# Single attention: one chain of GpSimd operations for the three norms of a round, and row pairs added on GpSimd instead of row sums on TensorE

## The diff under test

GpSimd now adds both pairs of rows (0 and 1, 2 and 3), TensorE's `combine` is gone, and VectorE adds the two pair sums to X one after the other, from SBUF. The mean and variance of the three norms that a round handles (sequences t + 2, t - 1 and t - 4) go to neighbouring columns of one tile, and one chain of four GpSimd operations (`roots`) does all three: the negated means, the variances plus eps, the power, and their product. It waits for the statistics of all three. The gate is multiplied into gamma once, ahead of the rounds. The orders of TensorE and ScalarE are new, and on VectorE `update` now comes after `last_stats`; it waits for the chain of its own round.

```diff
+        FIRST_ROOTS, LAST_ROOTS = -2, NB + 3
+        def roots_done(t):
+            return 4 * (t - FIRST_ROOTS) + 4
+        def norms_of(t):
+            return {i: t + o for i, o in enumerate((2, -1, -4)) if 0 <= t + o < NB}
...
-            def root1(s):
-                root(nc, pool, c, s, s_mv1, s_r1, 1e-5)
-            def pairs(s):
-                if s.n >= ALL_BY_PE:
-                    pool.wait_ge(s_got[s.n % 3], 16 * (s.n // 3) + 16)
-                    nc.gpsimd.tensor_tensor(got[:, s.n % 3, 0], got[:, s.n % 3, 0], got[:, s.n % 3, 1], ALU.add).then_inc(s_pair, 1)
-            def root2(s):
-                own = slice(s.p, s.p + 1)
-                pool.wait_ge(s_mv2, s.n + 1)
-                after(pool, s_xn, s.n - 1)
-                inverse_root(v2[:, own], r2[:, own], mv2[:, s.p, 1:2], 1e-6, s_r2, 3 * s.n)
-                pool.wait_ge(s_r2, 3 * s.n + 2)
-                nc.gpsimd.tensor_scalar(n2[:, own], mv2[:, s.p, 0:1], r2[:, own], -1.0, ALU.mult, ALU.mult).then_inc(s_r2, 1)
-            def root3(s):
-                own = slice(s.p, s.p + 1)
-                pool.wait_ge(s_mv3, s.n + 1)
-                after(pool, s_out, s.n - 1)
-                inverse_root(v3[:, own], r3[:, own], mv3[:, s.p, 1:2], 1e-6, s_r3, 3 * s.n)
-                pool.wait_ge(s_r3, 3 * s.n + 2)
-                nc.gpsimd.tensor_scalar(rg[:, own], r3[:, own], c.gates[:, gate:gate + 1], None, ALU.mult).then_inc(s_r3, 1)
-            each_round([(pairs, 3), (beta_rows, 1), (root1, 2), (root2, -1), (root3, -3)], LOW, HIGH)
...
+            def pairs(n):
+                pool.wait_ge(s_got[n % 3], 16 * (n // 3) + 16)
+                for j in (0, 2):
+                    nc.gpsimd.tensor_tensor(got[:, n % 3, j], got[:, n % 3, j], got[:, n % 3, j + 1], ALU.add).then_inc(s_pair, 1)
+            def roots(t):
+                norms, old = norms_of(t), norms_of(t - 2)
+                own, i = slice(min(norms), max(norms) + 1), t % 2
+                if 0 in norms:
+                    pool.wait_ge(s_mv1, norms[0] + 1)
+                if 1 in norms:
+                    pool.wait_ge(s_mv2, norms[1] + 1)
+                if 2 in norms:
+                    pool.wait_ge(s_mv3, norms[2] + 1)
+                if 0 in old:
+                    pool.wait_ge(s_hn, old[0] + 1)
+                if 1 in old:
+                    pool.wait_ge(s_xn, old[1] + 1)
+                if 2 in old:
+                    pool.wait_ge(s_out, old[2] + 1)
+                if t > FIRST_ROOTS:
+                    pool.wait_ge(s_root, roots_done(t - 1))
+                nc.gpsimd.tensor_scalar(minus[:, own], mvs[:, i, own, 0], -1.0, None, ALU.mult).then_inc(s_root, 1)
+                nc.gpsimd.tensor_tensor(var[:, own], mvs[:, i, own, 1], eps[:, own], ALU.add).then_inc(s_root, 1)
+                pool.wait_ge(s_root, roots_done(t) - 2)
+                nc.gpsimd.tensor_tensor(inv[:, i, own], var[:, own], c.half[:, :].broadcast_to([P, own.stop - own.start]),
+                                        ALU.pow).then_inc(s_root, 1)
+                pool.wait_ge(s_root, roots_done(t) - 1)
+                nc.gpsimd.tensor_tensor(off[:, i, own], minus[:, own], inv[:, i, own], ALU.mult).then_inc(s_root, 1)
+            for t in range(LOW, HIGH):
+                if 0 <= t + 3 < NB:
+                    pairs(t + 3)
+                if 0 <= t + 1 < NB:
+                    beta_rows(t + 1)
+                if FIRST_ROOTS <= t <= LAST_ROOTS:
+                    roots(t)
...
-            def combine(s):
-                pe.wait_ge(s_got[s.n % 3], 16 * (s.n // 3) + 16)
-                after(pe, s_x, s.n)
-                after(pe, s_pair, s.n + 1 - ALL_BY_PE)
-                for j in range(TOPK):
-                    if j == 1 and s.n >= ALL_BY_PE:
-                        continue
-                    mm = nc.tensor.matmul(psG[:, 0:D], c.ident, got[:, s.n % 3, j], start=(j == 0), stop=(j == TOPK - 1))
-                mm.then_inc(s_g, 1)
...
-            each_round([(combine, 2), (turn_weights, -1), (turn_rows, -2), (turn_in, 1), (values, -1), (scores, 0), (hidden, -2),
-                        (output, -3)], LOW, HIGH)
+            each_round([(turn_weights, -1), (turn_in, 1), (values, -1), (scores, 0), (turn_rows, -2), (output, -3), (hidden, -2)],
+                       LOW, HIGH)
...
             def norm(s):
-                act.wait_ge(s_r1, 3 * s.n + 3)
+                act.wait_ge(s_root, roots_done(s.n - 2))
                 after(act, s_T, s.n - 2)
-                nc.scalar.activation(hn[:, s.n % 3], c.X[:, s.n], ACT.Identity, scale=c.rstd[:, s.n:s.n + 1],
-                                     bias=c.tmp[:, s.n:s.n + 1]).then_inc(s_hn, 1)
+                after(act, s_y, s.n - 2)
+                nc.scalar.activation(hn[:, s.n % 3], c.X[:, s.n], ACT.Identity, scale=inv[:, s.p, 0:1],
+                                     bias=off[:, s.p, 0:1]).then_inc(s_hn, 1)
             def centre(s):
-                act.wait_ge(s_r2, 3 * s.n + 3)
+                act.wait_ge(s_root, roots_done(s.n + 1))
                 after(act, s_T2, s.n - 1)
-                nc.scalar.activation(xn[:, s.p], y[:, s.p], ACT.Identity, scale=r2[:, s.p:s.p + 1],
-                                     bias=n2[:, s.p:s.p + 1]).then_inc(s_xn, 1)
+                nc.scalar.activation(xn[:, s.p], y[:, s.p], ACT.Identity, scale=inv[:, 1 - s.p, 1:2],
+                                     bias=off[:, 1 - s.p, 1:2]).then_inc(s_xn, 1)
...
-            each_round([(centre, -2), (norm, 1), (turned, -1), (affine, -2), (rows, 1), (exps, 0), (hidden, -2)], LOW, HIGH)
+            each_round([(turned, -1), (centre, -2), (hidden, -3), (rows, 1), (inner_rows, -2), (exps, 0), (outer_rows, -2), (norm, 2)],
+                       LOW, HIGH)
...
+            def roots_read(s, t):
+                if t - 2 >= FIRST_ROOTS:
+                    dve.wait_ge(s_root, roots_done(t - 2))
             def add(s):
-                dve.wait_ge(s_g, s.n + 1)
-                nc.vector.tensor_tensor(c.X[:, s.n], psG[:, 0:D], c.X[:, s.n], ALU.add).then_inc(s_x, 1)
-                dve.wait_ge(s_x, s.n + 1)
+                for j in range(2):
+                    dve.wait_ge(s_pair, 2 * s.n + j + 1)
+                    after(dve, s_x, 2 * s.n + j)
+                    nc.vector.tensor_tensor(c.X[:, s.n], got[:, s.n % 3, 2 * j], c.X[:, s.n], ALU.add).then_inc(s_x, 1)
+                dve.wait_ge(s_x, 2 * s.n + 2)
                 nc.vector.bn_stats(c.stats[:, s.n, 0:6], c.X[:, s.n]).then_inc(s_st1, 1)
                 dve.wait_ge(s_st1, s.n + 1)
-                nc.vector.bn_aggr(c.mv[:, s.n, :], c.stats[:, s.n, 0:6]).then_inc(s_mv1, 1)
+                roots_read(s, s.n - 2)
+                nc.vector.bn_aggr(mvs[:, s.p, 0], c.stats[:, s.n, 0:6]).then_inc(s_mv1, 1)
...
-                nc.vector.bn_aggr(mv3[:, s.p], st3[:, s.p]).then_inc(s_mv3, 1)
+                roots_read(s, s.n + 4)
+                nc.vector.bn_aggr(mvs[:, s.p, 2], st3[:, s.p]).then_inc(s_mv3, 1)
                 dve.wait_ge(s_mv3, s.n + 1)
-                nc.vector.scalar_tensor_tensor(t_[:, s.p], psO[:, s.p, 0:D], mv3[:, s.p, 0:1], gamma, ALU.subtract, ALU.mult) \
+                nc.vector.scalar_tensor_tensor(t_[:, s.p], psO[:, s.p, 0:D], mvs[:, s.p, 2, 0:1], gg[:, :], ALU.subtract, ALU.mult) \
                   .then_inc(s_t, 1)
             def update(s):
                 dve.wait_ge(s_t, s.n + 1)
-                dve.wait_ge(s_r3, 3 * s.n + 3)
+                dve.wait_ge(s_root, roots_done(s.n + 4))
                 dve.wait_ge(s_xb, s.n + 1)
-                nc.vector.scalar_tensor_tensor(c.X[:, s.n], t_[:, s.p], rg[:, s.p:s.p + 1], c.X[:, s.n], ALU.mult, ALU.add) \
+                nc.vector.scalar_tensor_tensor(c.X[:, s.n], t_[:, s.p], inv[:, s.p, 2:3], c.X[:, s.n], ALU.mult, ALU.add) \
                   .then_inc(s_out, 1)
                 dve.wait_ge(s_out, s.n + 1)
                 nc.vector.bn_stats(c.stats[:, s.n, 0:6], c.X[:, s.n])
-            each_round([(add, 2), (attended, -1), (tops, 0), (update, -4), (last_stats, -3)], LOW, HIGH + 1)
+            each_round([(add, 2), (attended, -1), (tops, 0), (last_stats, -3), (update, -4)], LOW, HIGH + 1)
```

More of the change, by code:

```diff
@@ L2092, in single_attention @@
         st2, st3 = ph.sb("st2", [P, 2, 6]), ph.sb("st3", [P, 2, 6])
[L2093 to L2096, removed]
+        mvs, var, inv, off = ph.sb("mvs", [P, 2, 3, 2]), ph.sb("var", [P, 3]), ph.sb("inv", [P, 2, 3]), ph.sb("off", [P, 2, 3])
+        eps, minus = ph.sb("eps", [P, 3]), ph.sb("minus", [P, 3])
+        gb, gg, bb = ph.sb("gb", [P, D]), ph.sb("gg", [P, D]), ph.sb("bb", [P, KC])
+        psF, psT, psS, psV, psX, psH = (ph.ps(n, [P, 512]) for n in ("psF", "psT", "psS", "psV", "psX", "psH"))
         psO = ph.ps("psO", [P, 2, 512])
         s_got, s_cT, s_cv = ([ph.sem(f"{n}{i}") for i in range(3)] for n in ("got", "cT", "cv"))
```

(68 more changed lines are left out.)

## What the kernel has to compute

```python
x = x + tanh(g_ffn[0]) * L0_ffn(...)          # routed experts: each token has four rows in DRAM, to be added up
x = x + tanh(g_xattn[1]) * L1_xattn(layernorm(x), ctx, ctx, ...)     # this stage; layernorm has eps 1e-5

def L1_xattn(Q, K, V, W1, b1, W2, b2, gamma, beta):     # 16 sequences of 128 tokens, 256 features, one head
    att = softmax(Q @ K.T / sqrt(256 + 1e-8))
    X = layer_norm(Q + att @ V)                           # layer_norm: eps 1e-6, gamma, beta
    ffn = relu(X @ W1 + b1) @ W2 + b2
    return layer_norm(ffn + X)
```

## Baseline

| what | value |
|---|---|
| time, median of 3 runs | 1678.15 us (1675.67 to 1680.81) |
| the profiled execution, its time and its span | 1681.19 us, span 1679.4 us |
| single attention: first row sums on TensorE to the last update of X | 362.3 to 468.1 us |
| one round in the middle of it (start of `combine`'s add on VectorE to the next) | 400.95 to 406.32 us |
| `combine` on TensorE, 385 to 438 us | 14.4 us, 59 products of 380 ns |
| VectorE `update` of X, and the statistics behind it | 476 ns and 427 ns each |
| GpSimd `root1` in that round: first operation starts, third ends | 403.13 and 404.37 us |
| GpSimd add of one pair of rows, 128x256 | 727 ns |
| GpSimd operation on one column (eps added) | 231 ns |
| granted TensorE clock, 345 to 480 us | 1.00 |

### Its profile

One profiled execution on the slowest core, in us unless ns is written; L12 is line 12 of the kernel. 1 busy time (PEld: TensorE's weight loads), 2 busy tenths in 40 slices (PEclk: granted clock), 3 DMA queues, 4 the chain that ended last, 5 costly groups with the idle time before them and its releaser, 6 DMA issues. The chain is left out here.

```text
span 1679.4 us, 39434 instructions
## 1 busy us (share of the span) xinstructions
PE 1594.0 (95%) x12232; PEld 1275.1 (76%) x12245; DVE 1175.1 (70%) x3923; ACT 940.8 (56%) x2555; POOL 904.6 (54%) x1227
## 2 busy tenths in 40 slices
PE   6999889989889999999999999988998999989998
PEld 4777568867756777777787777767786888977886
DVE  4787766636757777777777777746887576646875
ACT  3677445537655666566665666527874244424453
POOL 2356576557655555554555545421477444457863
PEclk9999899999999999999999999999999999999999
DMA  4334177656134000000000000014443555542210
GB/s 146 104 111 120 66 231 223 180 198 226 52 111 156 4 5 4 6 4 5 4 4 6 5 4 4 6 52 136 155 171 107 176 142 151 148 144 91 65 43 27
DMA packets 83996, 150.84 MB, mean 90 GB/s; under 512 B 12208, under 2 KB 61584, under 8 KB 81616
## 3 DMA queue, kind: packets, MB, share of 16 engines
q1 hardware_dynamic: 70064, 108.71, 21.2%
q0 software_dynamic: 13728, 39.60, 6.5%
HBM read 90.12 MB, written 56.07 MB: 87 GB/s over the span
## 5 line engine op out<-in xcount | busy, mean ns | idle before, releaser
L2611 PE MATMUL L1f_psQ<-L1f_xT,arena 128*128 128x128 f32 x1408 | 174.0, 277 | 0.9 <-ACT L1f_xT L2689 0.9
L2478 POOL TENSOR_TENSOR L1f_pr<-L1f_pr,L1f_rs 128x512 f32<-128x512 f32 x64 | 66.6, 1040 | 200.2 <-DVE L1f_rs L2809 127.1
L2611 PEld LDWEIGHTS L1f_psQ<-L1f_xT,arena 128*128 128x128 f32 x1408 | 170.9, 193 | 4.5 <-ACT L1f_xT L2689 1.1
L2707 ACT ACTIVATE L1f_sg<-L1f_psQ,vec1f 128x128 f32<-128x128 f32 x192 | 63.4, 364 | 133.3 <-PE L1f_psQ L2611 133.2
L3044 POOL DMA_INDIRECT outs_L2f<-L2f_tiles_ys,L2f_tiles_spot x79 | 76.5, 968 | 96.2 <-DVE L2f_tiles_spot L3337 65.6
L2535 PE MATMUL L1f_psQ<-arena,L1f_hT 128*128 128x512 f32 x256 | 118.4, 605 | 0.6 <-ACT L1f_hT L2696 0.6
L2471 POOL TENSOR_TENSOR L1f_rn<-L1f_ss,L1f_root_c 128x8 f32<-128x8 f32 x64 | 104.5, 1641 | 11.2 <-DVE L1f_ss L2799 8.0
L2658 ACT ACTIVATE L1f_pr<-L1f_masked,L1f_mx 128x128 f32<-128x128 f32 x256 | 81.4, 390 | 42.9 <-DVE L1f_mx L2771 42.9
L2488 POOL TENSOR_TENSOR L1f_rot<-L1f_qn,L1f_sinT 128x256 f32<-128x256 f32 x128 | 104.4, 846 | 0.0
L1045 ACT ACTIVATE L0x_pr<-L0x_psS,L0x_nmx 128x128 f32<-128x128 f32 x256 | 75.6, 423 | 43.4 <-DVE L0x_nmx L1215 43.4
L3044 POOL DMA_INDIRECT outs_L0f<-L0f_tiles_ys,L0f_tiles_spot x79 | 75.9, 961 | 42.8 <-ACT L0f_tiles_ys L3205 34.1
(11 more groups left out here) (565 smaller groups left out, 4558.7 us busy)
## 6 DMA issues: line engine op xcount, KB each, us to landing
L0f_tiles_xs<-rows_L0f SPq DMA_DIRECT2D x79, 144.0 KB, 2.7
L2f_tiles_xs<-rows_L2f SPq DMA_DIRECT2D x79, 144.0 KB, 2.4
arena<-in_w_L2f SPq DMA_DIRECT2D x8, 1120.0 KB
arena<-in_w_L1f SPq DMA_DIRECT2D x8, 1088.0 KB, 7.2
L1x_got<-outs_L0f SPq DMA_DIRECT2D x16, 512.0 KB, 4.0
L3x_got<-outs_L2f SPq DMA_DIRECT2D x16, 512.0 KB, 3.7
arena<-in_w_L0f SPq DMA_DIRECT2D x8, 768.0 KB, 4.6
given_L2x<-hr_L0f SPq DMA_DIRECT2D x10, 512.0 KB, 3.0
```

The costliest lines, as they stand in the source:

```text
L2611: mm = nc.tensor.matmul(out, w, xT[:, k], start=(k == 0), stop=(k == KC - 1), skip_group_check=True)
```

## A guess before measuring

A VectorE and GpSimd ring was taken to bound steady rounds: 2.9 + 2.05 + 0.95 = 5.9 us against 5.37, about +0.5 us in some 12 rounds, +6 us, plus perhaps 1 to 2 in the opening: 1685 us, range 1677 to 1691.

## Measured

Run time went up by 0.64%.

The changed kernel takes 1689.6 us (median of 5 runs, 1688.65 to 1690.46), against 1680.54 us for the kernel before in the runs beside it. The ratio is 1.0064, with a 95% interval of 1.0052 to 1.0077: it is 0.6% slower.

What follows compares the result with a forecast made beforehand.

Steps and rivals of the forecast that it cites:

- The ring of VectorE and GpSimd: Steady rounds: the chain waits for statistics of `attended`, `update` in the same VectorE round waits for the chain; 5.9 us a round.
- the maximum of the scores and the statistics of the last norm fit into VectorE's wait: VectorE's steady round: `tops` and `last_stats` run while it waits for the chain, at no cost.
- Its length, 5.9 us: Steady round of VectorE and GpSimd: adds to statistics, chain, then `update` sum to 5.9 us, against 5.37 before.
- 2.9, 2.05 and 0.95 us: Steady round: VectorE's adds to second norm's statistics 2.9, GpSimd's chain with hand-overs 2.05, `update` with its statistics 0.95 us.
- +0.5 us in some 12 rounds: +6 us: Steady rounds: each about 0.5 us longer than before, in some 12 of them, +6 us in all.
- The opening, 1 to 2 us: Opening rounds: GpSimd's two adds and longer chain for each sequence may lose 1 to 2 us more.
- The drain about the same: Drain at the end of the rounds: its time stays about the same.
- TensorE and GpSimd no longer set the pace: Steady rounds: TensorE loses 14.4 us of row sums; GpSimd has two pairs (1.45 us), beta add (0.73) and one chain.
- The other side: Rival: shorter chain, VectorE's 5.0 us bounds the round, 0.3 us a round back, 1673 us; faster by over 0.3% got 0.13.

## Review

### Why the prediction missed the size: the right ring, with durations that were too short

1685 us with a range of 1677 to 1691 was forecast, and slower as the likeliest side; 1689.6 us was measured, inside the range, but 9 to 11 us above the kernel before where 7 were forecast.

**Main cause.** Moving the row sums from TensorE to GpSimd and VectorE is what costs. With the other part of the change alone, the single chain and the new orders, the kernel took 1676.4 us, ratio 0.9986 (0.9974 to 0.9998), and its nine middle rounds 49.1 us, against 48.6 before and 57.8 with the whole change. What the row sums lengthen is one ring: VectorE's adds up to the statistics of the second norm, GpSimd's chain, VectorE's `update`. With the row sums left on TensorE it closes at 5.51 us (2.39 + 1.86 + 1.26), with them moved at 6.46 (3.33 + 1.87 + 1.26). About half of the 0.94 us is the second add, and 0.42 us is that the adds collide with GpSimd's adds: with those cut to one column the first part took 2.91 us. In the opening the same move leaves TensorE idle, and the first two rounds take 15.3 us where they take 11.1 with the row sums left on TensorE.

With the row sums moved and the three chains and old orders kept, the kernel took 1698.7 us, 20 us above the kernel before. There VectorE's adds collide with nothing (420 ns) and `update` waits for no chain of its own round; what sets the round is GpSimd's own work, one operation behind the other, 6.36 us in most rounds. The single chain shortens that work, and the whole change took 9 us less than this kernel. But in the traces the stage shows only 1.8 us of it (124.3 against 122.5 us), since the ring takes the place of GpSimd's work as the limit; where the rest of the 9 us lies stays open.

**The ring of VectorE and GpSimd: right.** The prediction said that VectorE's `update` waits for a chain which itself waits for statistics from the middle of the same VectorE round, so that first part + chain + `update` is the length of a round. The trace after closes on exactly these three. With `update` moved one round later, out of the ring, the nine middle rounds fell from 57.8 to 49.5 us and the time to 1682.2 us. That the maximum of the scores and the statistics of the last norm fit into VectorE's wait and cost nothing was right too: 0.60 us of the wait are left behind them.

**Its length, 5.9 us: too small, and this is the step that failed.** The terms were 2.9, 2.05 and 0.95 us; measured are 3.33, 1.87 and 1.26. The last was taken from a row in which GpSimd didn't get in the way. The first used a mean of 483 ns for an add, which hides what was to come: of the eight adds in that row seven took 391 to 426 ns, and one took 924 ns beside GpSimd's adds. In the changed kernel VectorE's adds and `update`, both with two operands in SBUF, run beside GpSimd's 128x256 adds and take 630 and 877 ns on average. With GpSimd's adds cut to one column they took 416 and 484 ns, and the round was 5.64 us, in parts 2.91, 1.87 and 0.86; so the forecast sum was even a little long for a round without contention, and contention adds 0.8 us to it. The end of the chain releases `update` and the pair adds in the same moment, so that this collision comes in every round.

**+0.5 us in some 12 rounds: +6 us.** It was +9.2 us, over nine middle rounds of about +1.0 us. The number of rounds was too high and the loss in each too small.

**The opening, 1 to 2 us: too small, and only in part for the reason that was given.** The reason named was GpSimd's longer work for each sequence. That shows before the first maximum of the scores, which came 15.4 us into the stage instead of 12.8; with GpSimd's adds cut to one column it came at 12.1. Unforeseen was TensorE's clock: with the row sums gone it idles, the granted clock falls to 0.50, and two groups of filler products (seven each, which compute nothing that is used) stand on the path and take 3.1 and 3.2 us, where one of them took 1.67 before. The first two rounds grew by 3.9 us. Without those products they took 9.9 instead of 15.3 us, of which 2.1 were lost again in the next two.

**The drain about the same: missed.** The last two rounds are 1.1 us shorter and the stretch behind them 1.9. These 3 us were not forecast, and it is luck that they made up for a part of the two losses that were forecast too small. The kernel with the chain and the new orders alone has the same short last rounds (9.0 us), the one with only the row sums moved has not (10.4). So it comes with the chain and the orders; which of these two does it was not separated, but the place of `update` has a part in it, as with `update` one round later the last two rounds took 10.1 us again.

**TensorE and GpSimd no longer set the pace: right.** GpSimd waits 2.4 us ahead of each chain, and TensorE is busy in 29.23 of 44 us. But freeing TensorE, busy in 13.15 of 13.25 us before, gave nothing. GpSimd had no room either: its idle time before lay between its own dependent operations, and from 400 to 438 us it never waited for another engine. And VectorE, which had room, got its second add on the ring. **The other side** of the forecast, a round set by VectorE's own 5.0 us and 1673 us in all, didn't come about even with `update` moved, which left 5.5 us a round; VectorE's adds were still slow there (658 ns), and what else holds that round was not tested.

### What to carry to other kernels

A busy engine is worth relieving only where those that take its work have room on their own rings: follow which piece waits for which inside one round, add up the ring with the new operations in it, and price operations with two SBUF operands by rows where the other of VectorE and GpSimd is busy. A mean over a group can mix both cases: ask for the shortest and the longest too. A piece that waits for a result begun in its own round belongs one round later, if its buffers allow it. Work taken from TensorE where it is sparse, as in an opening, can also take its clock: look at the granted clock of that stretch and at what stands on the path there.

### What the runs showed of the hardware

- An `update` of 128x256 float32 with two SBUF tensors took 476 to 484 ns where GpSimd ran no add of that size beside it and 877 ns on average beside one; VectorE's plain adds went from 416 to 630 ns on average, up to 931 ns for one. GpSimd was slowed as well, from 727 to 819 ns and from 731 to 908 ns. VectorE's operation with one operand in PSUM kept its 484 ns beside GpSimd's add, and the statistics of one tensor their 428.
- GpSimd's power on three columns took 0.86 to 0.88 us in the middle rounds, in line with the 573 and 1045 ns for one and four; on one column it took 0.55 to 0.64 us otherwise, but 0.80 to 0.81 in two of the changed kernel's last chains.
- Two transposes in six microseconds in an opening were followed by a granted clock of 0.50 that lasted, with the filler products left out, until past 382 us: the lower clock reached into rounds 3 and 4, 16 us behind the idle stretch.
